# Building a graph's adjacency matrix in PSUM blocks of seven steps, with the relation counts taken in the same pass

## What was changed

Windows are now 10 nodes wide, which gives 728 steps, in 104 blocks of seven. `histogram` goes. A block owns half of PSUM: eight slots of 256 columns. Each of its seven steps is a matmul that is summed into the slot of its window (a register's value, counted from the last window of the block before), and a second, 10 columns wide, that sums type one-hots times destination one-hots into the last columns of the same slot, in partitions 64 to 79. Matmuls with zeros open and close the block. Slot 0 is added to the matrix by VectorE; slots 1 to 7 are copied into it by one ScalarE instruction. The next block overwrites what was copied too far, so the matrix isn't cleared. VectorE makes the row one-hots of a block in one comparison, from rows that ScalarE spreads. The degrees come from 25 small matmuls at the end. `x` is loaded whole, into the matrix's own place, for its peak. The stores of the steps move into `build_steps`, which also computes the new quantities, and the edge types are picked there and no longer in `edge_steps`.

```diff
-BUILD_W = 8
-BUILD_WINDOWS = NODES_P // BUILD_W
-BUILD_STEPS = EDGE_TILES + BUILD_WINDOWS
+BUILD_W = 10
+BUILD_WINDOWS = -(-NODES // BUILD_W)
+BUILD_STEPS = EDGE_TILES + BUILD_WINDOWS - 1
+BUILD_B = 7
+BUILD_BLOCKS = BUILD_STEPS // BUILD_B
...
-        sums = [sc.ps(f"sums{v}", [P, parts, 512]) for v in range(3 if parts > 1 else 5 if with_kinds else 4)]
...
-        values = [src_f, dst_f, tile_f, wts]
+        sums = [sc.ps(f"sums{v}", [P, parts, 512]) for v in range(4)]
...
+        with_kinds = places is None
...
+        values = [src_f, dst_f, tile_f, kind_f if with_kinds else wts]
...
-            sp.dma_start(wts[:, :, :], by_tile(io["wts_t"][0:EDGE_TILES])).then_inc(loaded, 16)
             if with_kinds:
                 sp.dma_start(kind_i[:, :, :], by_tile(io["rel_t"][0:EDGE_TILES])).then_inc(loaded, 16)
+            else:
+                sp.dma_start(wts[:, :, :], by_tile(io["wts_t"][0:EDGE_TILES])).then_inc(loaded, 16)
+            for to, held in stores:
+                sp.dma_start(to, held).then_inc(kept_stored, 16)
+            if stores:
+                sp.wait_ge(kept_stored, 16 * len(stores))
...
+                if window & (window - 1) == 0:
+                    shift = window.bit_length() - 1
+                else:
+                    shift = 15
+                    own(nc.vector.tensor_scalar(first[:, :], first[:, :], float(-(-(1 << shift) // window)), None,
+                                                ALU.mult))
...
             own(nc.vector.tensor_copy(raw[:, :], src))
             own(nc.vector.tensor_scalar(raw[:, :], raw[:, :], P - 1, None, ALU.bitwise_and))
...
-                act.wait_ge(used, i * 16 + n * 8 + 8)
-                nc.scalar.activation(self.hot[:, n * 8:n * 8 + 8, :].rearrange("p k e -> p (k e)"),
-                                     self.distance[:, n, :, :].rearrange("p k e -> p (k e)"), ACT.Relu, bias=1.0,
-                                     scale=-1.0).then_inc(self.ready, 1)
+            own(nc.vector.tensor_scalar(keep["col"][:, at], col[:, :], 1.0, None, ALU.subtract))
+            own(nc.vector.scalar_tensor_tensor(win[:, :], win[:, :], 1.0, ok2[:, :], ALU.add, ALU.mult))
+            own(nc.vector.tensor_scalar(keep["marks"][:, at, 1], win[:, :], 1.0, None, ALU.subtract))
+            own(nc.vector.tensor_copy(keep["marks"][:, at, 0], kind))
+        own(nc.vector.memset(base[:, 0:1], 0.0))
+        own(nc.vector.tensor_copy(base[:, 1:BUILD_BLOCKS], line[:, 0:BUILD_BLOCKS - 1, BUILD_B - 1]))
+        own(nc.vector.tensor_scalar(keep["first_column"][:, :], base[:, :], float(BUILD_W), None, ALU.mult))
+        own(nc.vector.tensor_tensor(spot[:, :, :], line[:, :, :],
+                                    base[:, :].unsqueeze(2).broadcast_to([1, BUILD_BLOCKS, BUILD_B]), ALU.subtract))
+        own(nc.vector.tensor_scalar(keep["slot"][:, :], spot[:, :, :].rearrange("p b s -> p (b s)"), 256.0, None,
+                                    ALU.mult))
+    stores = [(io["kept_" + name], keep[name].ap()) for name in ("spots", "src_row", "column", "tile_window")]
+    staircase_steps(nc, "bsteps", io, BUILD_W, BUILD_STEPS, kept, stores=stores)
...
-def histogram(nc, io, keep):
-    GROUP = 8
...
-            nc.vector.memset(zero[:, :], 0.0).then_inc(zeroed, 1)
...
 def build_matrix(nc, io, keep):
 
...
+    B = BUILD_B
+    WIDE = NODE_TILES * BUILD_W
+    SLOT = 256
     with Scope(nc, "build") as sc:
...
-        first, second = sc.sem("first_half"), sc.sem("second_half")
-        hots_ready, multiplied, looped, tick = (sc.sem(n) for n in ("hots_ready", "multiplied", "looped", "tick"))
-        X_PART = 5
-        x_part = sc.sb("x_part", [P, 2, X_PART, D])
-        peaks = sc.sb("peaks", [P, NODE_TILES // X_PART])
-        x_loaded, x_taken, chain_sem = sc.sems("x_loaded", 2), sc.sem("x_taken"), sc.sem("chain")
+        distance = sc.sb("spread", [P, 2, B, P], F16)
+        row_hot = sc.sb("row_hot", [P, 2, B, P], F16)
+        col_hot = sc.sb("col_hot", [P, 2, B, WIDE], F16)
+        mark_hot = sc.sb("mark_hot", [P, 2, B, P + 64], F16)
+        zero = sc.sb("zero", [P, 2 * SLOT], F16)
+        counts = sc.sb("counts", [P, NODES_P])
...
         block = sc.block()
+        adj = keep["adj"]
+        x_all = adj[:, 0:2 * NODE_TILES * D // NODES_P, :].rearrange("p t d -> p (t d)").bitcast(F32)
 
         @block.sync
         def _(sp):
-            for n in range(NODE_TILES // X_PART):
-                if n >= 2:
-                    sp.wait_ge(x_taken, n - 1)
-                sp.dma_start(x_part[:, n % 2, :, :], io["x"][n * X_PART * P:(n + 1) * X_PART * P, :].rearrange(
-                    "(t p) f -> p t f", p=P)).then_inc(x_loaded[n % 2], 16)
+            sp.dma_start(x_all.rearrange("p (t f) -> p t f", f=D), io["x"].rearrange("(t p) f -> p t f", p=P)).then_inc(
...
-            chain(nc.vector.reduce_max(scale.peak[:, :], peaks[:, :], axis=AX.X))
+            nc.vector.memset(mark_hot[:, :, :, :].rearrange("p n k e -> p (n k e)").bitcast(F32), 0.0).then_inc(cleared, 1)
+            nc.vector.memset(zero[:, :], 0.0).then_inc(cleared, 1)
+            nc.vector.memset(counts[:, :], 0.0).then_inc(cleared, 1)
+            nc.vector.memset(ones[:, :], 1.0).then_inc(cleared, 1)
+            dve.wait_ge(x_loaded, 16)
+            chain(nc.vector.tensor_reduce(scale.peak[:, :], x_all, AX.X, ALU.max, apply_absolute_value=True))
...
-            dve.wait_ge(second, ROUND // 2)
+            nc.vector.memset(adj[:, :, 0:BUILD_W], 0.0).then_inc(cleared, 1)
+            dve.wait_ge(cleared, 5)
+            def hots(i, n):
+                at = bass.ds((i * 2 + n) * B, B)
+                dve.wait_ge(multiplied, i * 2 + n + 1)
+                dve.wait_ge(expanded, i * 2 + n + 1)
+                nc.vector.tensor_tensor(row_hot[:, n, :, :], keep["iota"][:, 0:P].unsqueeze(1).broadcast_to([P, B, P]),
+                                        distance[:, n, :, :], ALU.is_equal).then_inc(rows_made, 1)
+                nc.vector.tensor_tensor(
+                    mark_hot[:, n, :, 64:].rearrange("p k (m e) -> p k m e", e=64)[:, :, :, 0:RELS],
+                    keep["iota"][:, 0:RELS].unsqueeze(1).unsqueeze(1).broadcast_to([P, B, 2, RELS]),
+                    keep["marks"][:, at, :].unsqueeze(3).broadcast_to([P, B, 2, RELS]), ALU.is_equal)
+                for k in range(B):
+                    last = nc.vector.tensor_scalar(col_hot[:, n, k, :], keep["iota"][:, 0:WIDE],
+                                                   keep["col"][:, bass.ds((i * 2 + n) * B + k, 1)], None, ALU.is_equal)
+                return last
+            def join(b, n, column):
+                dve.wait_ge(copied, b * 2 + 6)
+                dve.wait_ge(joined, b * 2 + 4)
+                into = adj[:, :, bass.ds(column, BUILD_W)]
+                nc.vector.tensor_tensor(into, into, sums[:, n, 0:WIDE].rearrange("p (t c) -> p t c", c=BUILD_W), ALU.add).then_inc(joined, 1)
+                held = counts[64:64 + RELS, bass.ds(column, BUILD_W)]
+                nc.vector.tensor_tensor(held, held, sums[64:64 + RELS, n, WIDE - BUILD_W:WIDE], ALU.add).then_inc(joined, 1)
+            def columns_of(at):
+                return nc.values_load_multi_w_load_instructions(
+                    keep["first_column"][0:1, at], engines=[mybir.EngineType.DVE], min_val=0,
+                    max_val=NODES_P - (B + 1) * BUILD_W,
+                    skip_runtime_bounds_check_because="the columns are the chip's own, of at most the last window")[1]
+            for n in range(2):
+                hots(0, n).then_inc(joined, 2)
+            hots(1, 0)
+            with dve.Fori(0, BUILD_BLOCKS // 2 - 2) as i:
...
+                columns = columns_of(bass.ds(i * 2, 2))
+                join(i * 2, 0, columns[0])
+                hots(i + 1, 1)
+                join(i * 2 + 1, 1, columns[1])
+                hots(i + 2, 0)
+            columns = columns_of(slice(BUILD_BLOCKS - 4, BUILD_BLOCKS))
+            join(BUILD_BLOCKS - 4, 0, columns[0])
+            hots(BUILD_BLOCKS // 2 - 1, 1)
+            for b in range(BUILD_BLOCKS - 3, BUILD_BLOCKS):
+                join(b, b % 2, columns[b - BUILD_BLOCKS])
+            dve.wait_ge(joined, BUILD_BLOCKS * 2 + 4)
+            nc.vector.nop().then_inc(counted, 1)
+            chain(nc.vector.memset(adj[:, :, BUILD_WINDOWS * BUILD_W:], 0.0))
+            chain(nc.vector.memset(adj[64:64 + RELS, NODE_TILES - 1, :].bitcast(F32), 0.0))
             change_loops(nc, keep, ALU.add, looped)
+            dve.wait_ge(degrees, 1)
+            chain(nc.vector.tensor_scalar(deg[:, :], sums[:, 0, 0:NODE_TILES], 1.0, None, ALU.add))
...
         def _(act):
-            rows.on_scalar(nc, act, keep, keep["cells"], BUILD_STEPS, multiplied)
+            def expand(i, n):
+                act.wait_ge(rows_made, i * 2 + n + 1)
+                act.sem_inc(tick, 1)
+                nc.scalar.activation(distance[:, n, :, :], keep["row"][:, bass.ds((i * 2 + n) * B, B)].unsqueeze(
```

(149 more changed lines are left out.)

190 lines of the change are left out of this document (30 added, 160 removed).

## What the kernel has to compute

```python
edge_index = jnp.stack([src, dst])
x = _layernorm(x + _L0_gnn_ref(x, edge_index, W1, b1, W2, b2))          # two GCN layers
x = _layernorm(x + _L1_gnn_ref(x, relvectors, ..., src, dst, edge_type))  # sum of x[src] + relvectors[type], GRU
x = _layernorm(x + _L2_gnn_ref(x, edge_index, edge_weight, edge_attr_64, ...))
x = _layernorm(x + _L3_gnn_ref(x, edge_index, W, b))                    # one GCN layer
# a GCN layer:
deg = segment_sum(ones, dst)               # of edges and self loops
norm = rsqrt(deg)[src] * rsqrt(deg)[dst]
agg = segment_sum((x @ W)[src] * norm[:, None], dst)
```

## Baseline

| | us |
|---|---|
| time, median of 3 (2700.08 to 2702.8) | 2701.37 |
| the profiled execution: time, span | 2703.1, 2701.4 |
| PE busy | 2037.5 (75%) |
| DVE busy | 1629.5 (60%) |
| ACT busy | 1165.6 (43%) |
| POOL busy | 554.5 (21%) |
| counting stage with its tail: first one-hot to the first column one-hot of the build | 88.83 to 250.10 |
| build loop: first column one-hot to the addition of the loops | 250.10 to 690.94 |

### Its profile

The page is one execution under the profiler, slowest core; times in us unless marked ns, Lnnn a source line. Parts: engine busy times, 40 slices in busy tenths (PEclk is TensorE's granted clock), DMA queues, the critical chain, the costliest instruction groups (busy, mean ns, idle before and its releaser), DMA issues. The chain is left out here.

```text
span 2701.4 us, 47242 instructions
## 1 busy us (share of the span) xinstructions
PE 2037.5 (75%) x8425; PEld 1121.9 (42%) x8426; DVE 1629.5 (60%) x5358; ACT 1165.6 (43%) x3173; POOL 554.5 (21%) x626
## 2 busy tenths in 40 slices
PE   4444666666697797599794958899899989965994
PEld 2231111111254454355452535555555555533553
DVE  3665888888501502600366858888888888856105
ACT  0503888888200100100131148777777777741000
POOL 0000000000000000100000146656656556521001
PEclk8555555555798898799897969989999999977997
DMA  0001000000355402300332346666666666666714
GB/s 24 13 0 52 0 0 0 0 0 0 93 176 162 128 24 88 123 27 26 109 97 70 107 130 182 181 171 177 180 185 180 172 175 184 175 195 198 229 62 152
DMA packets 228423, 286.93 MB, mean 106 GB/s; under 512 B 24049, under 2 KB 192333, under 8 KB 228390
## 3 DMA queue, kind: packets, MB, share of 16 engines
q1 hardware_dynamic: 187110, 148.25, 18.1%
q0 software_dynamic: 41280, 138.31, 17.3%
HBM read 225.44 MB, written 61.02 MB: 106 GB/s over the span
## 5 line engine op out<-in xcount | busy, mean ns | idle before, releaser
L1360 POOL DMA_INDIRECT edge_kv<-kv,edge_src_now x440 | 466.0, 1059 | 201.7 <-issue 105.8
L1381 PE MATMUL edge_ps_d<-edge_w,edge_attr 65*128 65x512 f32 x880 | 446.2, 631 | 81.0 <-DMA edge_attr<-attr_t 54.1
L718 PE MATMUL agg_sums<-first_adj,agg_parts 128*128 x2400 | 419.8, 338 | 65.7 <-DVE agg_parts L672 65.7
L571 PE MATMUL build_part<-build_col_hot,build_row_hot 128*128 128x200 f16 x816 | 277.4, 348 | 182.5 <-DVE build_col_hot L507 107.2
L718 PEld LDWEIGHTS agg_sums<-first_adj,agg_parts 128*128 128x128 f16 x2400 | 236.4, 99 | 250.2 <-issue 86.0
L548 DVE TENSOR_TENSOR first_adj<-first_adj,build_part 128x200 f32 x816 | 288.7, 354 | 1.2
L1496 DVE SCALAR_TENSOR_TENSOR edge_prod<-edge_ps_q,all_q_scale,edge_kv 128x256 f32<-128x256 f32 x440 | 203.5, 480 | 93.4 <-DMA edge_kv<-kv,edge_src_now 81.8
L1381 PEld LDWEIGHTS edge_ps_d<-edge_w,edge_attr 65*128 65x128 f32 x880 | 158.1, 198 | 231.7 <-issue 228.6
L256 ACT ACTIVATE build_distance<-all_iota,build_row_now 128x128 f16<-128x128 f16 x816 | 249.3, 387 | 3.3
L1434 ACT ACTIVATE edge_d_kv<-edge_ps_d 128x512 f32<-128x512 f32 x440 | 233.2, 600 | 39.9 <-PE edge_ps_d L1381 38.8
L571 PEld LDWEIGHTS build_part<-build_col_hot,build_row_hot 128*128 128x128 f16 x816 | 85.3, 105 | 374.5 <-DVE build_col_hot L507 371.2
(11 more groups left out here) (240 smaller groups left out, 2139.4 us busy)
## 6 DMA issues: line engine op xcount, KB each, us to landing
adj_copy<-first_adj SPq DMA_DIRECT2D x8, 2500.0 KB
second_adj<-adj_copy SPq DMA_DIRECT2D x6, 2500.0 KB, 10.0
edge_attr<-attr_t SPq DMA_DIRECT2D x440, 32.5 KB
edge_dst_all<-dst_place SPq DMA_DIRECT2D x110, 128.0 KB, 4.2
agg_t<-agg_staged SPq DMA_DIRECT2D x64, 200.0 KB, 1.9
agg_raw<-x SPq DMA_DIRECT2D x75, 128.0 KB, 2.2
gcn_agg<-agg_t SPq DMA_DIRECT2D x75, 128.0 KB, 2.7
edge_kv<-kv,edge_src_now POOLq DMA_INDIRECT x440, 4.4
```

Of the source, the lines that this page charges most:

```text
L571: nc.tensor.matmul(part[:, k % GROUP, 0:NODE_TILES * BUILD_W], rows.hot[:, k, :], col_hot[:, k % GROUP, :], start=True, stop=True).then_in ...
L718: last = nc.tensor.matmul(ps[:, par, h, 0:CHUNK], parts[:, s, part, h * P:(h + 1) * P], adj[:, s, bass.ds((j * 2 + par) * CHUNK, CHUNK)], ...
L1360: nc.gpsimd.indirect_dma_start(kv[:, k, :], None, io["kv"], bass.IndirectOffsetOnAxis(ap=src_now[:, k:k + 1], axis=0), bounds_check=NODES_ ...
L1381: nc.tensor.matmul(ps_d[:, k % G, :], attr[:, k, :], w[:, :], start=True, stop=True).then_inc(multiplied, 1)
```

## Expected

VectorE bounded the old build; new blocks were put at 3.2 to 3.6 us on VectorE, up to 4.6 on TensorE. 161 + 441 less 45 + 5 + 10 + 405 saves about 137 us: 2565 us, range 2480 to 2650.

## Timing with the edit

Run time went down by 6.7%.

The kernel after takes 2516.24 us (median; 2513.95 to 2527.76), against 2700.72 us before on the same chip: a ratio of 0.9331, 95% interval 0.930 to 0.9361. The 2565 us forecast was 49 us too high, inside its range.

A forecast was written before the change was run, and what follows sets the result against it.

The forecast's parts named there:

- the main cause: Ahead of the first aggregation: the counting stage and load of x, 161 us, go, and the saving comes off the end.
- The opening: Start of the build: load and peak of x, memsets, first one-hots 45 us, longer step computation 5 us, replacing 161 us.
- the loop: Build loop: 441 us for 816 steps becomes 405 us for 104 blocks.
- the tail: End of the build: ten us added for the degrees.
- 3.9 us a block: Build loop: time taken for each of 104 blocks, giving 405 us.
- VectorE at 3.2 to 3.6 us a block: Build loop: VectorE's one-hots, row comparison, marks, joins, waits and registers, 3.2 to 3.6 us a block.
- the row comparison: VectorE in each block: one comparison of 896 elements, 0.6 to 1.05 us, by the 1.22 us for 1024.
- TensorE's matmuls: Build loop at half clock: seven 250-column matmuls with companions and weight loads, nine with zeros, about 3.6 us a block.
- register reads on TensorE: Build loop: register loads on top of the matmuls bring TensorE from about 3.6 up to 4.6 us a block.
- the prediction's upper bound: Build loop: TensorE's matmuls plus register loads, up to 4.6 us a block.
- The clock: TensorE: a denser engine may get a higher clock; 0.88 was granted at 9.5 of 14 us busy.
- the way to a slower time: Build loop: half clock, 14 register loads, zeros and PSUM waits reach 5.7 us a block, 593 us, about 2752 us; slower 0.05.

## Review

### Why the kernel became faster, and where the prediction was right and wrong

Forecast were 2565 us, 2480 to 2650, and a faster kernel with a chance of 0.93; measured were 2516.24 us against 2700.72 us before. The direction and the main cause were right, and the gain was larger than thought.

**The main cause.** The separate counting stage is gone, and with it the clearing of the matrix that ran beside it: the first one-hot of the build begins at 110.9 us, not at 250.1 us, 139 of the 190.6 us by which the first aggregation starts earlier. With the counting stage alone taken out of the kernel before, it took 2588.06 us beside 2696.01 us, 108 us less, with 34 us of clearing left in the open. The stages run one after another, so this came off the end, as the prediction said.

**The loop gives 60 us more, because ScalarE does most of the moving.** It fell from 440.8 to 381.2 us although it now also makes the counts. VectorE adds one slot in eight to the matrix; ScalarE, with one instruction of 1.64 us, copies the other seven. With these copies put on VectorE the kernel took 2689.51 us, a ratio of 0.9982 to before: the loop took 555 us, 114 us more than before the change. So the moving to ScalarE is worth 174 us, without which the stage saved by the change would be spent again in the loop; the blocks in PSUM alone don't make it faster.

**The counts in the same pass aren't free.** Without them the kernel after took 2457.59 us and its loop 326.5 in place of 381.2 us, 55 us less. They replace a stage worth 108 us by the run without it, in which the clearing was laid open.

**The opening was mis-sized.** The prediction put 45 us for the load and peak of `x`, the memsets and the first one-hots, and 5 us for the longer step computation, in place of 161 us. Measured by the same ends: 22.1 us (88.8 to 110.9 us). The load of `x` was done 12.3 us after its issue, with the memsets under it; the peak took 6.8 us; and the first one-hots belong to the 104 blocks, where they were counted again. The trace of before had the size: there the load and peak of `x` took 18.3 us (231.8 to 250.1 us). So the opening came out 28 us shorter than forecast; the loop (405 us forecast, 381 measured) adds 24 and the tail 2, and the rest of the kernel took back about 6, which gives 48 of the 49 us by which 2565 us was too high.

**The loop's 3.9 us a block came out at 3.67, but its parts were mis-sized.** The prediction put VectorE at 3.2 to 3.6 us a block, and it needs 2.95 us; the row comparison, 0.6 to 1.05 us in the estimate, takes 0.625 us with 896 elements, where 1024 elements with an f32 operand, held along each row, took 1.22 us before. The Trainium skill, in "VectorE: DVE Perf Modes", section "What auto-detection actually checks", states that a two-source operation is done at double rate if every tensor is 16 bits wide with steps of one; all three are f16 here, and the two durations, 0.70 and 1.19 ns an element, agree with it, though no run varied the types alone. TensorE's matmuls were put at 3.6 us a block and take 2.0 us at the half clock. The prediction added about 1 us a block for register reads on TensorE, and that kind of cost was there: 14 words in 1.33 or 3.35 us, in turn, ahead of every two blocks. But not their sum with the matmuls sets the pace: VectorE does, and the excess of the long reads is laid on top. With the slots padded so that every read was short, the loop fell from 381.2 to 329.1 us, 52.1 us for 26 reads that were 2.0 us shorter; with constants in place of the slots, and so no reads, it took 312.5 us. Of the 3.67 us, 2.95 are VectorE's work and 0.55 its waits for TensorE (57 us in all), so that 3.9 us came near is in part luck: the prediction's upper bound was a sum for TensorE that was too long by 1.6 us a block and doesn't set the pace.

**The clock did not rise as hoped.** The prediction thought that a denser TensorE might be granted more. In the loop of after it was 0.54 to 0.57 of full speed at 58 to 59 us busy in 100; with the slots made constants, so that TensorE reads none, it was 0.50 at 74 us busy. Where it rose, it gave this loop next to nothing: a block with 250-column matmuls of 0.27 us took 2.13 us (418.30 to 420.43 us), one with matmuls of 0.37 us took 2.16 us (414.37 to 416.53 us). The forecast didn't rest on it, and the way to a slower time that it named (half clock, reads, zeros and waits at 5.7 us a block) failed on the matmuls, 2.0 us in place of 3.6 us.

**The tail** was put at 10 us more; it is 8.2 us more, with 10.8 us of matmuls for the degrees in it.

**A better version.** With eight words of slots for each block, read from multiples of 32 bytes, the kernel took 2448.72 us, a ratio of 0.9074 (0.9055 to 0.9093) to before where the change as made has 0.9331; the loop fell from 381 to 316 us. VectorE is busy 96 us in 100 of its loop.

### What to carry to other kernels

A pass over the same data with other keys can ride in a loop that already runs: here the counts cost 55 us inside it and 108 us as a stage. When VectorE is the bound, let ScalarE write most of the sums out of PSUM; here VectorE in turn took over the comparison of the row one-hots, 0.62 us a block, where the copies would have taken it 1.98 us. When registers are read in a loop, lay out each group of words at a multiple of 16 bytes and in multiples of four, and look at the reads on the engines' queues: the list of waits named a join of another engine where the read was the cause.

### What the runs showed of the hardware

The time of a read of registers from a table in on-chip memory went by its place and its number of words, on TensorE, VectorE and ScalarE:

| words, place of the first (bytes) | us |
|---|---|
| 24 at multiples of 32 (VectorE, before) | 1.60 |
| 16 at multiples of 64 (TensorE) | 1.10 |
| 14 at multiples of 16; 8 past one | 1.33; 3.33 |
| 8 at multiples of 32 (TensorE) | 0.59 |
| 7 at multiples of 16; elsewhere | 1.06; 1.70 |
| 4 at multiples of 16; 2 at multiples of 8 (VectorE) | 0.34; 0.53 |
| 4 at multiples of 16; 2 at multiples of 8 (ScalarE) | 0.31; 0.49 |

All fit fetches of about 0.24 to 0.34 us each, of four words from a multiple of 16 bytes or else of one word: 14 words are then five fetches or 14. That it is so inside was inferred from these times. The Trainium skill, "Runtime: NRT & Kernel Launch", section "Instruction fetch mechanics", states about 200 ns a register even in bulk, for loads that it describes as coming from HBM. The tables here lie on chip: 24 words in 1.60 us are 67 ns each and 14 misplaced ones 238 ns each, so the figure doesn't carry over to them.

TensorE's granted clock went down, not up, when its gaps closed: 0.54 to 0.57 with gaps of 1.8 and 3.8 us in turn, 0.50 with constant slots and more matmuls in the same time. In after, the two blocks behind a long read run without a gap from 412.35 to 416.53 us, and the next matmul, at 418.30 us, takes 0.27 us in place of 0.37 us (granted were 0.51 from 412.35 to 416.50 us and 0.87 from 418.30 to 420.40 us); with constant slots no two blocks run so, as each waits up to 0.8 us for VectorE. The other runs are alike. Where one read serves two blocks and some pairs of blocks run on with at most 0.2 us between them (the counts left out, the slots padded, 8 bytes off, or 16 words read), 0.55 to 0.59 was granted from 200 to 400 us; where a gap stands ahead of every block (seven or eight words for each block, the copies on VectorE), 0.50. No run varied the gaps alone, so what raised the clock stays open.
